# Context loads, folded keys, gain products and weight-group rounding moved in an eight-core two-layer transformer kernel

## The chip, the cores and the metric

The kernel runs on the 8 cores of one Trainium2 chip, once on each core, with no exchange between them. Each core has five engines with queues of their own, which execute in order: TensorE (PE, with its weight loads PEld), VectorE (DVE), ScalarE (ACT), GpSimd (POOL) and SyncE (SP, which here only issues DMAs). The metric is device microseconds of the slowest core.

## The reference

Two layers work on `x` (32 x 64 tokens of 256), with a context of the same shape. Each has a cross attention and a feed-forward part:

```python
x = x + L0_xattn(layernorm(x), ctx)   # 16 heads of 16; q, k, v, probabilities rounded to 8 bits
x = x + L0_ffn(layernorm(x))          # rows scaled by gains g1, g2, rounded to 8 bits; ternary w1, w2, w3
x = x + L1_xattn(layernorm(x), ctx)   # latent attention
x = x + L1_ffn(layernorm(x))          # ternary weights with one scale per 64 elements
```

```python
# L0_ffn
h = silu(linear_bit(x, w1, g1)) * linear_bit(x, w2, g2)
return linear_bit(h, w3, g3)
# linear_bit(x, w, g): xr = x * rsqrt(mean(x*x)) * g; scale each row by 127/max|xr|, round, times round(tanh(w/mean|w|))
# L1_xattn
kv_c = kv @ W_kvc                       # 64 wide
q_c = q @ W_dq                          # 96 wide
q_nope = q_c @ W_uq;  q_rope = rope(q_c @ W_qr)
k_nope = kv_c @ W_uk; k_rope = rope(kv_c @ W_kr); v = kv_c @ W_uv
scores = (q_nope . k_nope + q_rope . k_rope) * scale   # 16 heads, masked
out = softmax(scores) @ v @ W_o
# L1_ffn
gate, up = x @ ternary(w_gate_up)
out = rms_norm(silu(gate) * up) @ ternary(w_proj)
```

In the first layer's attention every query attends to the whole context (2048 keys); in the second layer's to the 64 keys of its own sequence.

## The kernel before, in words

Each core owns 4 of the 32 sequences, 256 rows of `x`, in two tiles of 128 (`NT` = 2), and computes keys and values of the whole context for itself. There are four stages, each a block with a barrier of the five engines at its end. Within a stage each engine's list is written out by hand, and semaphores join the lists; nothing is scheduled by a program.

1. `l0_keys_values`: context and weights are loaded; keys of four groups of 512 tokens (`keys(g)`: TensorE into `ps_k`, VectorE's rounding, ScalarE and GpSimd splitting them in bf16 parts), queries, values, and then TensorE turns 20 tiles (`turn(i)`) that VectorE moves to `kT`, `qT` when i is even and ScalarE when i is odd; then the values are rounded and turned. `total_weights` and `cut_weights` (ScalarE) make the first feed-forward part's ternary weights.
2. `l0_attention`: 32 rounds of scores, exponentials and weighted sums; the second layer's inputs are loaded meanwhile.
3. `l0_project_ffn`: the projection (`attended`), the first feed-forward part (gates in `gate_up`, `silu`, `h`, its product with the gain `hg`, the largest of it `hmax`, rounding to `h16`, the projection into `ps_y`), centring (`xc`) and the latent query `qc`. Into its gaps are put `fold_queries` (which folds the key's up-projection into the query's, `wqk`) and `fold_values`.
4. `l1_attention_ffn`: rope queries (`qr`) and latent queries (`qn`), `score(b)` for the 4 sequences, softmax (`shift`, `exp`, `divide`), `turn_probs`, `weigh`, `project`, then the last feed-forward part.

The ternary weights of that last part are made by GpSimd in six chunks of 128 x 1024. A chunk n needs `group_sums` and `group_scales` of it on VectorE, then `round_groups` (four operations) and `detour` (two) on GpSimd, then `turn_groups` on TensorE and `move_groups` on ScalarE into `wguT` (n < 4) or `wpT`. `make_groups` is `round_groups` and `detour`. Chunks 0 to 2 are made in stage 3, chunks 3 to 5 in stage 4:

```python
make_groups(k, pool, 3)
round_groups(k, pool, 4)
...
for b in range(BO - 1):
    if b + 1 in POOL_SHIFTS:
        shift(b + 1)
...
detour(k, pool, 4)
make_groups(k, pool, 5)
```

`project_h(t)`, the last product, needs all six chunks in place. `keep_warm` issues products nobody reads.

Of the kernel before, what the change touches and what calls it, by code (L numbers as in the profile page):

```python
# [13 lines left out]
ACT = mybir.ActivationFunctionType  # L14
# [92 lines left out]

def rsqrt(vec, link, y, v, tmp):
# [61 lines left out]
def start(k):  # L170
# [46 lines left out]
TURNED = 3  # L217
BIAS_ROWS = 65
# [3 lines left out]
def l0_keys_values(k):  # L222
# [50 lines left out]
    (xn_ready, x_turned, xT_ready, q_made, q_steps, q8_ready, q_rows_ready) = k.sems(  # L273
        "q", "xn_ready x_turned xT_ready q_made steps q8_ready rows_ready")
# [26 lines left out]
    with nc.Block() as block:  # L301
        @block.sync
        def _(sp):
# [23 lines left out]
        def _(pe):  # L327
# [49 lines left out]
            def turn(i):  # L377
# [32 lines left out]
            keep_warm(pe, ps_v[0][:, 0:P], k.ident16[:], k.ident16[:], 24)  # L410
# [25 lines left out]
        def _(act):  # L436
# [32 lines left out]

            act.wait_ge(bias_loaded, DMA)  # L470
# [26 lines left out]
            cut_weights(0)  # L497
            high(2)
# [16 lines left out]
            cut_weights(2)  # L515
# [27 lines left out]
        def _(vec):  # L543
            def queries():
                link = chain(vec, q_steps)
# [30 lines left out]
            def move_tiles(first, end):  # L576
                for i in range(first, end, 2):
# [31 lines left out]
            keys(1)  # L609
            keys(2)  # L610
# [104 lines left out]
def l1_begin(k):  # L715
# [8 lines left out]
    k.wqk = k.sb_later("wqk", [QC, H1, KVC])  # L724
# [1175 lines left out]
```

## Time and profile before

| | us |
|---|---|
| median of 3 runs | 278.3 (275.54 to 278.65) |
| the profiled execution | 279.24 |
| its slowest core's span (core 7) | 277.4 |
| spans of cores 0 to 7 | 273.0, 271.7, 273.6, 276.6, 270.1, 269.2, 276.1, 277.4 |
| busy on core 7: DVE, PE, ACT, POOL | 219.5, 209.9, 174.0, 164.4 |

The time is that of the slowest core and includes what lies before the first and after the last instruction, 1.84 us in the profiled execution (279.24 less 277.4). Core 7's stages begin at 0, 69.0, 167.4 and 213.8 us. Since the cores don't wait for each other, a change has to shorten every late core to shorten the time. The last store ends 2.1 us after the last VectorE instruction.

### The profile page before, as it was taken

Reading aid. Unit: us, or ns where it says so; the run is one execution under the profiler, and the core shown is the slowest. Engines: PE = TensorE matmul, PEld = TensorE weight load, DVE = VectorE, ACT = ScalarE, POOL = GpSimd, SP = SyncE. Lnnn points to the kernel's source line nnn. Section 1 sums busy time; section 2 is a strip of 40 time slices with the busy share of each in tenths; the row PEclk is TensorE's granted clock in tenths of the full one; section 3 lists DMA queues with packets and bytes.
Section 4 is the critical chain, followed back from the end, with each engine's and each line's share of the span. In section 5 each row is a group of like instructions: output and inputs, shape, how many; then the busy total and the mean of one; then the engine's idle time right before and its main releaser. Section 6 shows DMA issues by size and latency. Waiting matters only on the chain. (4 is left out here: it accounts for less than half of the span.)

```text
span 277.4 us, 5030 instructions; the slowest of 8 cores (269.2 to 277.4 us)
## 1 busy us (share of the span) xinstructions
PE 209.9 (76%) x1945; PEld 142.1 (51%) x1945; DVE 219.5 (79%) x445; ACT 174.0 (63%) x207; POOL 164.4 (59%) x115
## 2 busy tenths in 40 slices
PE   3589998847767678667657598845658999798795
PEld 3365675546234445445334465622435889464374
DVE  1668489794898999999999977759987548947685
ACT  3306858887699999999999954485512053445410
POOL 7006445500437788888887668769294995798000
PEclk9999899977897989999999977998795799999999
DMA  3998000000499960000000002000000000000001
GB/s 83 300 326 272 5 1 0 2 0 0 88 173 268 238 237 13 2 0 2 0 2 1 4 2 99 14 0 2 0 0 4 0 0 5 0 0 2 0 0 38
DMA packets 9908, 15.15 MB, mean 55 GB/s; under 512 B 1341, under 2 KB 7549, under 8 KB 9662
## 3 DMA queue, kind: packets, MB, share of 16 engines
q1 hardware_dynamic: 7550, 13.28, 16.4%
q0 software_dynamic: 2336, 1.57, 4.1%
q8 instruction: 15, 0.25, 0.4%
q14 instruction: 7, 0.06, 0.1%
HBM read 16.16 MB, written 0.26 MB: 59 GB/s over the span
## 5 line engine op out<-in xcount | busy, mean ns | idle before, releaser
L1021 DVE TENSOR_SCALAR_CACHE_REDUCE neg_scores<-ps_s,neg_q_step 128x1024 f32<-128x1024 f32 x64 | 80.2, 1278 | 3.5 <-PE ps_s L967 3.5
L1089 POOL TENSOR_SCALAR probsT<-words 128x2048 bf16<-128x2048 uint8 x31 | 58.5, 1897 | 22.4 <-ACT words L943 11.9
L1050 ACT ACTIVATE probs<-neg_scores,exp_bias 128x2048 uint8<-128x2048 f32 x32 | 63.9, 1999 | 3.5 <-DVE exp_bias L1026 3.4
L967 PE MATMUL ps_s<-kT,qT 128*128 128x512 bf16 x128 | 41.0, 411 | 3.1 <-DVE neg_scores L1021 1.6
L977 PE MATMUL ps_w<-ident,probs 128*128 128x128 bf16 x244 | 19.8, 226 | 23.8 <-DVE words L941 13.7
L977 PEld LDWEIGHTS ps_w<-ident,probs 128*128 128x128 bf16 x244 | 15.5, 101 | 36.8 <-issue 33.4
L991 PEld LDWEIGHTS ps_o<-v_int,probsT 128*128 128x128 bf16 x512 | 17.4, 98 | 11.1 <-POOL probsT L1089 2.8
L527 POOL TENSOR_TENSOR rest<-kf,parts 128x1024 f32<-128x1024 f32 x4 | 8.5, 2131 | 24.5 <-ACT parts L442 24.5
L342 PE MATMUL ps_k<-w_qkv,condT 128*128 128x256 f32 x64 | 18.6, 427 | 5.2 <-DMA condT<-in_condT 5.0
L943 ACT ACTIVATE words<-ps_w 128x1024 uint16<-128x1024 uint16 x20 | 20.4, 1018 | 2.9 <-PE ps_w L977 2.9
L674 POOL TENSOR_TENSOR g_hat<-g_w,g_inv 128x1024 bf16<-128x1024 bf16 x6 | 11.4, 1900 | 16.5 <-issue 9.4
L991 PE MATMUL ps_o<-v_int,probsT 128*128 128x16 bf16 x512 | 17.8, 170 | 3.0 <-POOL probsT L1089 1.5
L342 PEld LDWEIGHTS ps_k<-w_qkv,condT 128*128 128x128 f32 x64 | 12.5, 215 | 9.5 <-issue 7.3
L373 PE MATMUL ps_v<-condT,w_qkv 128*128 128x512 f32 x32 | 15.0, 613 | 0.0
L394 PE MATMUL ps_t<-ident,parts 128*128 128x128 bf16 x128 | 10.1, 249 | 5.5 <-DVE kT L579 4.5
L685 POOL TENSOR_TENSOR g_w<-g_w,g_hat 128x1024 bf16<-128x1024 bf16 x6 | 13.6, 2268 | 0.5
L684 POOL TENSOR_TENSOR g_hat<-g_hat,g_w 128x1024 bf16<-128x1024 bf16 x6 | 13.6, 2264 | 0.4
L967 PEld LDWEIGHTS ps_s<-kT,qT 128*128 128x128 bf16 x128 | 9.5, 101 | 7.0 <-DVE neg_scores L1021 3.8
L394 PEld LDWEIGHTS ps_t<-ident,parts 128*128 128x128 bf16 x128 | 9.3, 114 | 6.8 <-DVE kT L579 4.8
L562 DVE TENSOR_REDUCE ps_small<-ps_k 128x64 f32<-128x1024 f32 x4 | 4.9, 1230 | 9.2 <-PE ps_k L329 9.2
L529 POOL TENSOR_TENSOR parts<-rest,parts 128x1024 bf16<-128x1024 f32 x4 | 8.5, 2130 | 5.7 <-ACT parts L446 5.7
L1492 ACT ACTIVATE a_qn<-ps_aq 128x512 f32<-128x512 f32 x4 | 2.4, 598 | 14.9 <-PE ps_aq L1692 14.9
(296 smaller groups left out, 515.3 us busy)
## 6 DMA issues: line engine op xcount, KB each, us to landing
w_o<-in_W_oH SPq DMA_DIRECT2D x1, 2048.0 KB, 21.9
condT<-in_condT SPq DMA_DIRECT2D x3, 512.0 KB, 7.8
w<-in_L_ffn_w1T SPq DMA_DIRECT2D x1, 1024.0 KB, 11.1
w<-in_L_ffn_w2T SPq DMA_DIRECT2D x1, 1024.0 KB, 13.7
w<-in_L_ffn_w3T SPq DMA_DIRECT2D x1, 1024.0 KB, 17.2
g_w<-in_L_ffn_w_gate_up POOLq DMA_DIRECT2D x1, 1024.0 KB, 14.5
uqT<-in_W_uqT SPq DMA_DIRECT2D x1, 768.0 KB, 7.8
wqr<-in_W_qr_twice SPq DMA_DIRECT2D x1, 768.0 KB, 16.7
```

The source lines that it names most:

```text
L342: pe.matmul(ps_k[:, i, :], condT[:, b, tok], w[:, b, D:2 * D], start=(b == 0), stop=False)
L373: last = pe.matmul(ps_v[n % 2][:], w[:, b, 2 * D + c * P:2 * D + (c + 1) * P], condT[:, b, j * 512:(j + 1) * 512], start=(b == 0), stop=(b ...
L394: last = pe.transpose(ps_t[i % TURNED][:, a, :], rows[:, a, :], k.ident16[:])
L684: link(pool.tensor_tensor(hat, hat, w, ALU.subtract))
L685: pool.tensor_tensor(w, w, hat, ALU.add).then_inc(k.g_made, 1)
L943: eng.activation(to, source, ACT.Copy).then_inc(words_by_act, 1)
L967: last = pe.matmul(ps_s[m % SLOTS][:, j * 512:(j + 1) * 512], k.qT[:, t, h % 2, h // 2, :], k.kT[:, h // 2, cols], start=True, stop=True)
L977: last = pe.transpose(to, rows[:, b * P:(b + 1) * P], k.ident16[:])
L991: last = pe.matmul(k.ps_o[:, n * HD0:(n + 1) * HD0], probsT[:, n % BUFS, b, r, :], k.v_int[:, b, r, h * HD0:(h + 1) * HD0], start=(b + r = ...
L1021: vec.tensor_scalar(neg[:, n % NEGS, c * HALF:(c + 1) * HALF], ps_s[m % SLOTS][:], k.neg_q_step[:, t, h:h + 1], None, ALU.mult, ALU.min, a ...
L1050: act.activation(probs[:, n % BUFS, :], neg[:, n % NEGS, :], ACT.Exp, bias=bias[:, n % BUFS:n % BUFS + 1], scale=-1.0, accum_out=k.expsum[ ...
L1089: pool.tensor_scalar(probsT[:, n % BUFS], flat(words[:, n % WORD_BUFS]).bitcast(U8).rearrange("p (b n r) -> p b r n", r=2, n=P), 1.0, 0.0, ...
```

## The change

Stage 1. ScalarE's queue issues the two halves of the first context group, at the head of its list; SP issues the key weights ahead of `x`. The products that nobody reads are 18 of 512 columns instead of 24 of 128. Of the 20 turned tiles ScalarE moves eight (`TILES_BY_ACT`), VectorE twelve, which are put between the steps of the rounding of the values. ScalarE's `cut_weights(1)` and `(2)` are earlier.

Stage 3. The gains `g1`, `g2` are loaded in stage 2, and ScalarE copies them to PSUM (`ps_gains`). ScalarE's row rounding stands ahead of the moves of folded weights. `hg` is made by GpSimd in four halves (`gain(n)`), between the parts of chunk 1; `group_sums(2, 4)` stands after the second `h`. ScalarE loads the table of the root ahead of the squares, and centres (`centre`) instead of VectorE. `fold_queries` gives `wqk` turned, and `fold_keys` multiplies it with the latent keys into `kk`, in four parts.

Stage 4. `qn` and its products are gone: `score_latent(b)` multiplies `qc` with `kk` (two products of 512 columns), `score(b)` adds the rope part. `turn_groups(2)` stands after the last score, and ScalarE's `move_groups(2)` ahead of the first `exp`. Chunk 2's `detour` and chunk 3's `round_groups` are made ahead of the softmax, `detour(3)` and chunks 4 and 5 behind it, and all four probabilities are divided by GpSimd. VectorE sums chunks 4 and 5 at the head of the stage.

```diff
@@ stage 1
             sp.dma_start(bias[:], k.ins["bias_qk"]).then_inc(bias_loaded, DMA)
+            sp.dma_start(w[:, :, D:2 * D], k.ins["W_k"]).then_inc(wk_loaded, DMA)
             sp.dma_start(k.x[:], k.ins["x"].rearrange("(t p) d -> p t d", p=P)).then_inc(x_loaded, DMA)
-            sp.dma_start(w[:, :, D:2 * D], k.ins["W_k"]).then_inc(wk_loaded, DMA)
-            for sem, cols in ((cond_half_loaded, slice(0, GTOK // 2)), (cond_loaded[0], slice(GTOK // 2, GTOK))):
-                sp.dma_start(condT[:, :, cols], context[:, :, cols]).then_inc(sem, DMA)
...
-            keep_warm(pe, ps_v[0][:, 0:P], k.ident16[:], k.ident16[:], 24)
+            keep_warm(pe, ps_v[0][:], k.ident16[:], k.ident16[:].unsqueeze(1).to_broadcast([P, 4, P]), 18)
...
+            context = k.ins["condT"].rearrange("(b p) n -> p b n", p=P)
+            for sem, cols in ((cond_half_loaded, slice(0, GTOK // 2)), (cond_loaded[0], slice(GTOK // 2, GTOK))):
+                act.dma_start(condT[:, :, cols], context[:, :, cols]).then_inc(sem, DMA)
...
             cut_weights(0)
+            cut_weights(1)
...
@@ new functions
+def fold_keys(k, pe, a, to):
+
+    for i in range(2):
+        for r in range(2):
+            half = slice(r * KVC, (r + 1) * KVC)
+            last = pe.matmul(to[r][0:QC, i, :], k.wqk[half, 2 * a + i, :], k.kvT[half, r, :], start=True, stop=True)
+    last.then_inc(k.kk_made, 1)
+
+
+def move_keys(k, act, a, source):
+
+    act.wait_ge(k.kk_made, a + 1)
+    for r in range(2):
+        last = act.activation(k.kk[:, r, 2 * a:2 * a + 2, :], source[r][0:QC], ACT.Copy)
+    last.then_inc(k.kk_moved, 1)
...
@@ stage 3
+            act.wait_ge(k.gains_loaded, 2 * DMA)
+            act.wait_ge(rows_ready, NT)
+            act.activation(ps_gains, k.gains[:], ACT.Copy).then_inc(gains_ready, 1)
             root(0)
-            for a in range(EARLY_FOLDS):
-                move_folded(k, act, a, ps_vo[a % 2])
+            move_queries(k, act, 0, ps_qk[0])
             round_rows(0)
+            move_queries(k, act, 1, ps_qk[1])
+            move_rows(0)
             root(1)
-            move_rows(0)
...
-                vec.tensor_tensor(hg[:, t], flat(h[:, t]), gain3[:], ALU.mult).then_inc(hg_ready, 1)
...
+                    if n == 1:
+                        group_sums(k, vec, 2, 4)
+                        group_scales(k, vec, 2, 4)
...
+            def gain(n):
+                t, j = divmod(n, 2)
+                pool.wait_ge(h_ready, n + 1)
+                pool.tensor_tensor(hg[:, t, j * N2:(j + 1) * N2], h[:, t, j], gain3[:, j * N2:(j + 1) * N2], ALU.mult).then_inc(hg_ready, 1)
+
             make_groups(k, pool, 0)
-            pool.wait_ge(level_ready, 2 * NT)
-            make_groups(k, pool, 1)
+            ternary_groups(k, pool, 1)
+            pool.wait_ge(gain3_loaded, DMA)
+            gain(0)
+            gain(1)
+            scale_groups(k, pool, 1)
+            gain(2)
+            gain(3)
             pool.wait_ge(h16_ready, NT)
-            make_groups(k, pool, 2)
+            detour(k, pool, 1)
+            round_groups(k, pool, 2)
...
@@ stage 4, ScalarE
-            for g in range(G):
-                act.wait_ge(q_made, 3 * g + 3)
-                act.activation(qn[:, 2 * g:2 * (g + 1), :], ps_q[2][:], ACT.Copy).then_inc(nope_ready, 1)
-                if g == 1:
-                    move_groups(k, act, 2, ps_g4[0])
+            act.activation(k.unused[:], k.ones[:, 0:1], ACT.Exp)
+            move_groups(k, act, 2, ps_g4[0])
...
@@ stage 4, GpSimd
-            make_groups(k, pool, 3)
-            round_groups(k, pool, 4)
+            detour(k, pool, 2)
+            round_groups(k, pool, 3)
...
-            detour(k, pool, 4)
+            detour(k, pool, 3)
+            make_groups(k, pool, 4)
             make_groups(k, pool, 5)
@@ stage 4, TensorE
+            def score_latent(b):
+                keys = slice(b * S, (b + 1) * S)
+                if b == 2:
+                    pe.wait_ge(rope_ready, 2 * G)
+                for r in range(2):
+                    pe.matmul(ps_s[b][r * S:(r + 1) * S], k.qc[:, keys], k.kk[:, r, :, keys], start=True, stop=False)
...
+            score_latent(0)
+            score_latent(1)
             for b in range(BO):
+                if b >= 2:
+                    score_latent(b)
                 score(b)
-                if b == 1:
-                    turn_groups(k, pe, 3, ps_g4[1])
+            turn_groups(k, pe, 2, ps_g4[0])
...
+            gate_up(2)
+            turn_groups(k, pe, 4, ps_g4[1])
+            turn_h(1)
+            gate_up(3)
+            pe.wait_ge(hT_ready, 2)
+            turn_groups(k, pe, 5, ps_g4[1])
+            turn_h(2)
+            pe.wait_ge(k.g_moved, NR)
             project_h(0)
```

ScalarE at the head of stage 4, before: `a_qn` is the latent query, `wguT` a moved chunk, `a_ex` the exponential.

```order
111 L1488 UNCONDITIONAL_BRANCH
112 L1492 ACTIVATE a_qn<-ps_aq 128x512 x2
113 L708 ACTIVATE wguT<-ps_ap 128x4x2x128
114 L1492 ACTIVATE a_qn<-ps_aq 128x512 x2
115 L1498 ACT_TABLE_LOAD
116 L1498 ACTIVATE a_ex<-a_sm 128x512
117 L708 ACTIVATE wguT<-ps_ao 128x4x2x128
118 L1498 ACTIVATE a_ex<-a_sm 128x512
```

And in the changed kernel:

```order
131 L1589 ACT_TABLE_LOAD
132 L1589 ACTIVATE unused<-ones 128x1
133 L744 ACTIVATE wguT<-ps_ap 128x4x2x128 [waits g_turned]
134 L1594 ACTIVATE a_ex<-a_sm 128x512 [waits a1_shifted] x2
```

The first exponential now stands behind the move of chunk 2, which waits for TensorE's turn of that chunk. TensorE's list in the changed kernel, from the head of stage 4 (`ps_aq<-qc,wqr` rope queries, `kk,qc` the latent scores, `kT,a_qr` the rope scores, `ident,g_w` a chunk turned):

```order
204 L1772 UNCONDITIONAL_BRANCH
205 L1778 MATMUL ps_aq<-qc,wqr 128x256 x16
206 L1786 MATMUL ps_as<-kk,qc 64x512 x4
207 L1794 MATMUL ps_as<-kT,a_qr 64x64 x32
208 L1786 MATMUL ps_aq<-kk,qc 64x512 x2
209 L1794 MATMUL ps_aq<-kT,a_qr 64x64 x16
210 L1786 MATMUL ps_aq<-kk,qc 64x512 x2
211 L1794 MATMUL ps_aq<-kT,a_qr 64x64 x16
212 L736 MATMUL ps_ap<-ident,g_w 128x128 x8
213 L1802 MATMUL ps_ap<-ident,a_probs 128x128 x4
```

The chunk's turn has gone from between the first rope queries to behind all four scores. GpSimd's list in stage 3 of the changed kernel (`f_hg` the gain products; before, it held three whole chunks and nothing else):

```order
60 L698 TENSOR_TENSOR g_hat<-g_w,g_inv 128x1024
61 L699 TENSOR_SCALAR g_q<-g_hat 128x1024
62 L700 TENSOR_SCALAR g_hat<-g_q 128x1024
63 L1411 TENSOR_TENSOR f_hg<-f_h,gain 128x512 x2
64 L707 TENSOR_TENSOR g_hat<-g_hat,g_scale 128x1024
65 L1411 TENSOR_TENSOR f_hg<-f_h,gain 128x512 x2
66 L720 TENSOR_TENSOR g_hat<-g_hat,g_w 128x1024
67 L721 TENSOR_TENSOR g_w<-g_w,g_hat 128x1024
68 L698 TENSOR_TENSOR g_hat<-g_w,g_inv 128x1024
```

The last two operations of chunk 2 have gone to the head of stage 4 for it, the last two of chunk 3 and the first four of chunk 4 behind the softmax.

## Rows read from the trace of the kernel before

**Rows 1.** Cores of the profiled execution: span, mean granted TensorE clock.

```profile
core 3: 276.6 us, clock 0.926
...
core 7: 277.4 us, clock 0.920
```

**Rows 2.** Core 7, stages 3 and 4: length, busy PE, PEld, DVE, ACT, POOL, PEclk, DMA share, GB/s.

```profile
167.40:213.80 46.40, 31.64 (x184) 19.54 (x184) 37.77 (x88) 21.97 (x36) 31.73 (x18) 0.83 0.05 17
213.80:277.40 63.60, 56.16 (x492) 41.71 (x492) 42.44 (x97) 20.67 (x33) 35.84 (x23) 0.96 0.02 5
```

**Rows 3.** Core 7, timeline of stage 1: start us, us, engine, instruction, [idle before <-releaser].

```profile
4.17 1.09 SPq L314 DMA_DIRECT2D condT<-in_condT  x2
...
10.33 2.04 PE L342 MATMUL ps_k<-w_qkv,condT 128*128 128x256 f32 x4 [5.04 <-DMA condT<-in_condT]
...
66.74 2.00 ACT L468 ACTIVATE tern<-w,w_inv 128x2048 int8<-128x2048 f32 x1
```

**Rows 4.** Core 7, timeline of stage 3, same columns.

```profile
168.54 2.28 DVE L656 TENSOR_REDUCE g_inv<-g_w 128x32 f32<-128x2048 bf16 x1
...
170.58 1.05 POOL L676 TENSOR_SCALAR g_hat<-g_q 128x1024 bf16<-128x1024 int8 x1
170.85 0.81 DVE L664 TENSOR_SCALAR g_scale<-g_inv 128x32 bf16<-128x32 f32 x1
...
174.33 0.42 DVE L1247 TENSOR_TENSOR x<-ps_fh,x 128x256 f32<-128x256 f32 x1 [2.01 <-DMA gain<-in_L_ffn_g]
...
177.74 0.22 DVE L1264 RECIPROCAL f_inv<-f_step 128x1 f32<-128x1 f32 x2
...
179.91 1.09 ACT L1184 ACTIVATE f_rounded<-f_xg,consts,f_inv 128x256 f32<-128x256 f32 x2
...
192.60 2.53 DVE L1284 TENSOR_TENSOR f_hg<-f_h,gain 128x1024 f32<-128x1024 f32 x1
...
196.79 0.23 DVE L1290 RECIPROCAL f_hinv<-f_hstep 128x1 f32<-128x1 f32 x2
...
204.35 3.40 DVE L1311 TENSOR_SCALAR f_xc<-x,mv_ln 128x256 f32<-128x256 f32 x2
```

**Rows 5.** Core 7, timeline of stage 4, same columns.

```profile
222.07 1.89 PE L1688 MATMUL ps_aq<-qc,wqr 96*128 96x256 f32 x8
...
231.28 0.62 PE L700 MATMUL ps_ao<-ident,g_w 128*128 128x128 bf16 x8
...
231.69 0.63 ACT L1498 ACTIVATE a_ex<-a_sm 128x512 f32<-128x512 f32 x1 [2.34 <-DVE a_sm L1571]
232.22 1.01 ACT L708 ACTIVATE wguT<-ps_ao 128x1024 bf16<-128x1024 bf16 x1
...
240.80 1.99 PE L1725 MATMUL ps_as<-wvo,a_oT 128*128 128x256 f32 x8 [0.69 <-ACT a_oT L1506]
...
244.88 1.90 POOL L674 TENSOR_TENSOR g_hat<-g_w,g_inv 128x1024 bf16<-128x1024 bf16 x1
...
253.29 2.18 POOL L685 TENSOR_TENSOR g_w<-g_w,g_hat 128x1024 bf16<-128x1024 bf16 x1
...
266.96 3.62 PE L1762 MATMUL ps_ax<-wpT,h_hT 128*128 128x256 f32 x16
```

**Rows 6.** Core 7, PE alone, in stretches: length, PE busy, PEclk, DMA share, GB/s.

```profile
188.90:191.90 3.00, 0.07 (x1) 0.94 0.00 0
191.90:194.00 2.10, 2.03 (x10) 0.50 0.00 0
...
227.30:231.20 3.90, 3.90 (x129) 1.00 0.01 4
```

**Rows 7.** Core 3, timeline: first key product, stage 4's first GpSimd instruction, first exponential.

```profile
11.40 2.05 PE L342 MATMUL ps_k<-w_qkv,condT 128*128 128x256 f32 x4 [6.11 <-DMA condT<-in_condT]
...
215.42 1.90 POOL L674 TENSOR_TENSOR g_hat<-g_w,g_inv 128x1024 bf16<-128x1024 bf16 x1 [3.71 <-POOLq L1167]
...
230.81 0.63 ACT L1498 ACTIVATE a_ex<-a_sm 128x512 f32<-128x512 f32 x1 [2.34 <-DVE a_sm L1571]
```

More of the change, by code:

```diff
@@ L105, in vec_chain, with pool_chain, link @@
     return link
+def pool_chain(k, pool):
+    def link(*several):
+        for ins in several:
+            k.pool_count += 1
+            ins.then_inc(k.pool_steps, 1)
+        pool.wait_ge(k.pool_steps, k.pool_count)
+    return link
 def rsqrt(vec, link, y, v, tmp):
@@ L190, in _ @@
         def _(pool):
-            link = chain(pool, ident_steps)
+            link = pool_chain(k, pool)
             pool.memset(k.ones[:], 1.0)
@@ L454, in move_tiles @@
             def move_tiles(first, end):
-                for i in range(first + 1, end, 2):
+                for i in (m for m in TILES_BY_ACT if first <= m < end):
                     act.wait_ge(tile_turned, i + 1)
@@ L544, in queries @@
             def queries():
-                link = chain(vec, q_steps)
+                link = vec_chain(k, vec)
                 vec.wait_ge(q_made, 1)
@@ L576, in move_tiles @@
             def move_tiles(first, end):
-                for i in range(first, end, 2):
+                for i in (m for m in range(first, end) if m not in TILES_BY_ACT):
                     vec.wait_ge(tile_turned, i + 1)
@@ L618, in _ @@
             largest_values(2)
+            first = GROUP_TILES[2]
+            move_tiles(first, first + 1)
             largest_values(3)
@@ L790, in load @@
             sp.dma_start(dst[:], k.ins[name]).then_inc(k.vo_loaded, DMA)
+        for dst, name in ((k.gains[:, 0, :], "L0_ffn_g1"), (k.gains[:, 1, :], "L0_ffn_g2")):
+            sp.dma_start(dst, k.ins[name].partition_broadcast(P)).then_inc(k.gains_loaded, DMA)
     def clear(self, pool):
@@ L796, in mask @@
     def mask(self, pool):
-        k, link, shape = self.k, chain(pool, self.mask_steps), [P, BO, S]
+        k, link, shape = self.k, pool_chain(self.k, pool), [P, BO, S]
         pool.wait_ge(self.mask_loaded, 2 * DMA)
@@ L853, in fold_queries @@
     pe.wait_ge(k.qk_loaded, 3 * DMA)
-    for h in range(H1 // 2):
-        last = pe.matmul(to[:, h, :], k.uqT[:, j * (H1 // 2) + h, :], k.ukT[:, j * (H1 // 2) + h, :], start=True, stop=True)
+    for n in range(H1 // 2):
+        p, r = divmod(n, 2)
+        h = j * (H1 // 2) + n
+        last = pe.matmul(to[r * KVC:(r + 1) * KVC, p, :], k.ukT[:, h, :], k.uqT[:, h, :], start=True, stop=True)
     last.then_inc(k.qk_made, 1)
@@ L1352, in _ @@
                 fold_queries(k, pe, j, ps_qk[j])
-            for a in range(EARLY_FOLDS):
-                fold_values(k, pe, a, ps_vo[a % 2])
             pe.wait_ge(k.tern_ready, NW)
@@ L1419, in _ @@
             last.then_inc(qc_made, 1)
-            warm(4)
+            pe.wait_ge(k.kk_moved, 3)
+            fold_keys(k, pe, 3, ps_kk[KEYS_TO[3]])
             for t in range(NT):
```

198 lines of the change are left out of this document (110 added, 88 removed).

## The prediction

> **What bounds the kernel now.** I read the table of cores first: the time is that of the slowest, and two are level, core 7 with 277.4 us and core 3 with 276.6 [rows 1], so an edit must shorten both. Then the busy table by stage [rows 2]: no engine fills stage 3 (DVE 37.8 of 46.4 us), while TensorE fills 56.2 of 63.6 in stage 4. Then the timelines. Stage 3 is a chain (projection, gates, `h`, its largest element, rounding, projection, centring) that passes from engine to engine: what counts there is what stands ahead of a link on its engine. Stage 4 is TensorE's list, with GpSimd's chunks beside it: the last chunk is ready at 255.5 (253.29 + 2.18), 11.5 us before `project_h(0)` at 266.96 [rows 5]. Counted from the stage's head (213.8 on core 7), the first exponential is at 17.9, `project(0)` at 27.0, `project_h(0)` at 53.2. On core 3, whose TensorE is at full clock there, the exponential is at 15.4 (230.81 less 215.42) and the stage takes 61.2 (276.6 less 215.42) instead of 63.6 [rows 1, 7].
>
> **Stage 1.** The context halves are issued 4.17 us into the span, and the first key product waits 5.04 us for them [rows 3]. Issued at the head of ScalarE's queue, which I put at 2.5, they gain at most 1.67; `x` lands later for it, behind the key weights, and holds the queries that `keys(1)` comes behind. At the end the weight cut of 2.00 us at 66.74 [rows 3] leaves the tail, and the tiles move between the steps of VectorE's rounding, which stays full. I take −1.0 on core 7, and −2.0 on core 3, whose first key product started 1.1 later (11.40 [rows 7]); bounds +0.5 (everything waits for `x`) and −3.5 (1.67 and nearly all of the 2.00).
>
> The same transfers are only cut up otherwise between two issuing queues. The Trainium skill, "DMA: Bandwidth & Descriptors", section "Issuing engines are not separate DMA queues", says that both run on the same 16 DMA engines and that a second issuer saves only the time of issuing, which speaks against more than that 1.67.
>
> **Stage 3, the gains.** VectorE's addition at 174.33 waits 2.01 us for the load of the gains [rows 4], which the change puts into stage 2: −2.0; next in line is the projection's product, done at 172.3. ScalarE rounds the rows at 179.91, though their factor is there at 177.96 (177.74 + 0.22) [rows 4]: the moves of folded weights stand ahead. Put behind, another −1.9. So the first rounding comes at 8.6 instead of 12.5.
>
> **Stage 3, `hg`.** VectorE's two products, 2.53 us for the second tile [rows 4], go to GpSimd as four of half the size. No such row exists: its 128x512 products in fp32 in the softmax are the nearest, with the 1.04 that its 128x1024 conversion takes too [rows 4] as their price. The two for the first tile end before the second tile's `h`; of the second tile, the last `h` and one or two products of 1.04 lie on the chain, where 2.53 lay. The later rows then move from −3.9 to about −4.3 at `f_hinv` (196.79 less 167.4 is 29.4; now 25.1).
>
> **Stage 3, centring.** VectorE's 3.40 for two tiles [rows 4] becomes two ScalarE operations of 128x256. I take 0.55 each (half of the 1.09 of L1184 for two such [rows 4]): −2.3, less some 0.6 for the hand-over between engines, −1.7. Moving keys ahead of it costs +0.9. `fold_keys` costs TensorE 8 passes of 256 columns each time: between 8 x 0.12 and 8 x 0.24 (1.89 by 8 [rows 5]), 1.0 to 1.9. TensorE has idle stretches for it, and at the upper end I let 1.2 through. Sum for core 7: −4.3 −1.7 +0.9 = −5.1; for core 3 I take −4.6, since its mean clock is higher [rows 1] and part of the gain is TensorE's slow time. Bounds −6 (the keys hidden too) and −2.
>
> **Stage 4, the head.** VectorE now sums two chunks: 2.28 us, the length of L656 at 168.54 [rows 4], where one takes about half. The scale operation behind it (L664) took 0.81 at 170.85 and ended with GpSimd's conversion (170.58 + 1.05) [rows 4]. After the change GpSimd begins with `detour(2)`, 4.4 us of two operations without a gap (2.18 for its second [rows 5], taken twice), so I expect L664 to hold to 4.4 and the first rope product at 5.0, where it was at 2.4 (+2.6). TensorE fills its two buffers by 1.8 and waits 3.8 for it.
>
> The Trainium skill, "SBUF — State Buffer", section "Who interferes with whom", calls the port pair that VectorE and GpSimd share an exclusive lock, held for the whole instruction. The trace agrees for L664 (0.81, ended together with GpSimd's operation), and by that rule an operation of GpSimd that is twice as long holds it twice as long. Without the rule the first rope product would be at 2.9, and the stage 2.1 us shorter.
>
> **Stage 4, the products.** Each pair of heads takes four passes of 256 columns: 1.89 for eight [rows 5], so some 0.93 a pair, as the ends overlap: the last pair ends at 5.65 + 6 x 0.93 = 11.2. Then the scores. Two whole ones fill 3.90 us of TensorE [rows 6], so the rope half is about 0.95 each; the latent part is four passes of 512 columns in two halves of the array, between 0.96 (the halves together) and 1.7 (one behind the other). I take 0.96, since the 3.90 has its products in such halves too, and they fit only if two run together. Four scores: 7.6, to 18.8. Turn of chunk 2, 0.62, move 1.01 [rows 5]: since ScalarE's move stands ahead of the first exponential and the turn behind all four scores, the exponential comes at 20.5. It was at 17.9 on core 7 and 15.4 on core 3. The halved scores don't help it: its own input would be there at 16.
>
> **Stage 4, the end.** All four divisions on GpSimd save 0.6, and `project(0)` comes at 29.05, 2.05 later than on core 7 before. Into TensorE's list ahead of `project_h(0)` go the turns of chunks 4 and 5 (0.6 each) and the wait for the last move (1.0), with 0.2 of hand-over: +2.4. So `project_h(0)` is at 53.2 + 2.05 + 2.4 = 57.7. GpSimd gives nearly the same: from the last division's end at 29.6 it has `detour` 4.4 and two whole chunks of 10.6 (244.88 to 255.47 [rows 5]), to 55.2, and with turn and move 57.0. The rest is as before, so the stage takes 63.6 + 4.5 = 68.1 on every core: +4.5 on core 7 and +6.9 on core 3.
>
> **The clock.** TensorE's wait of 3.8 us is new. After 3.00 us with 0.07 of work at 188.9, the granted clock fell from 0.94 to 0.50 of full speed (1.2 GHz) [rows 6]. I expect the same behind this wait, for a part of the rope products: up to +2.4 more, of which I take 1.4 on core 3 and 1.2 on core 7.
>
> **Sum.** Core 3: 276.6 −2.0 −4.6 +6.9 +1.4 = 278.3. Core 7: 277.4 −1.0 −5.1 +4.5 +1.2 = 277.0. The profiled execution lies 1.84 above its span (279.24 less 277.4) and 0.94 above the median of 278.3; so 278.3 + 1.84 − 0.94 = 279.2, in words: nothing gained, since stage 4 gives back what stage 3 saves. Changes under 2%, 5.6 us, can't be told from none here.
>
> **Rivals.**
> - *Stage 4 loses little* (faster). If GpSimd's detour doesn't hold VectorE, the first rope product is at 2.9 and everything behind 2.1 earlier, without the clock's fall. Stage 4 then costs +4.8 on core 3; with −3.5 in stage 1 and −6 in stage 3, core 3 has 271.9 and core 7 less, so the time is 272.8; with less from the early stages up to 276. For it speaks that L664 is small; against it the row in which it ended with GpSimd's operation. The whole gain needs all three at their good ends.
> - *TensorE stays at 1.2 GHz through queries and scores* (slower). The queries pace each other over VectorE and leave TensorE gaps; if the wait at the head and these gaps keep the clock at half, a pair takes 1.87, not 0.93, so 6 x 0.94 = 5.6 more, and the scores up to 7.6 more if none of them is fast again. From the point where the half clock lasts into the scores (over 5 us), the 1.4 becomes 7: core 3 at 284, the time 285. For it: the granted 0.50 in [rows 6]; against it the 1.00 at 227.3 [rows 6], in the same part of the stage.
> - *Stage 3's gain is lost behind GpSimd* (slower within 2%). The four products of `hg` stand between GpSimd's chunk operations of up to 2.2 us, and VectorE's maximum and the rounding wait for them. If each tile waits for one more such operation and VectorE is held by it, stage 3 gives 2 instead of 4.6: core 3 at 280.9, the time 281.8. For it: one queue in order. Against it: the order puts them right behind the operations that end when `h` does.
> - *GpSimd's late chunks are the bound.* They have 0.7 to spare; if VectorE holds some of the 14 operations left (4.4 + 10.6 + 10.6 us), as L664 was held, the end comes up to 3 later: 281.5.
>
> **Chances.** The sum 0.48 (276 to 281), rival one 0.19, half clock 0.16, stage 3 lost 0.12, chunks 0.05. The range leaves out half of the first rival's far end and the far end of the second: 271 to 286. Faster than 272.7 (2%): 0.17, the good end of rival one and of stage 1's and stage 3's bounds. Slower than 283.9: 0.18, rival two and the tail of the last. Within: 0.65.
>
> **What would show it.** Right: the gains' wait gone and `f_hinv` at about 25 in stage 3; at stage 4's head L664 ending with GpSimd's second operation, the first `a_qr` at 5; the chunk's move right ahead of the first exponential, at 20 to 21; the last chunk done at 55; `project_h(0)` at 57 to 58. Wrong: the first `a_qr` below 3.5, a granted clock of 0.5 in the scores, `hmax` waiting for GpSimd by over 1 us, or stage 1 shorter by over 2.

## The result, and the profile after

The changed kernel takes 282.36 us (median of 4 runs, 280.58 to 283.3) against 277.41 (275.54 to 278.65) for the kernel before: a ratio of 1.0177, 95% interval 1.0125 to 1.0228. It is slower, by 1.3 to 2.3%; whether the loss is over 2% stays unclear. Some executions of every kernel here are a few per cent slower, with a lower granted clock on one die: the ratios leave them out, the medians don't, and the profiled executions of experiment 5 and of the first kernel of experiments 6 to 8 are of that kind. The forecast was 279.2 in a range of 271 to 286. The time fits the range; the parts of the sum did less well. First the cores of the profiled execution (282.99 us): span and mean granted clock.

```profile
core 3: 281.0 us, clock 0.892
...
core 7: 276.7 us, clock 0.932
```

Core 7 (276.7) stands where core 3 was before (276.6), and core 3 is 4.4 us later than that. Core 7's stages 3 and 4, with the columns of [rows 2]:

```profile
167.85:206.20 38.35, 27.49 (x204) 16.18 (x205) 30.06 (x86) 26.78 (x49) 31.08 (x20) 0.96 0.05 14
206.20:276.70 70.50, 55.03 (x364) 37.25 (x364) 42.30 (x96) 18.44 (x30) 40.90 (x26) 0.90 0.01 4
```

Stage 3 is 8.0 us shorter (46.4 to 38.35), stage 4 is 6.9 longer (63.6 to 70.5). Taken over all cores, by the first GpSimd instruction of each stage:

| | before | changed |
|---|---|---|
| stage 2 begins (mean of 8) | 69.9 | 70.7 |
| stage 2 takes (mean) | 97.0 | 97.4 |
| stage 3 takes (mean) | 44.3 | 38.5 |
| stage 4 takes (median; core 3) | 62.1; 61.2 | 71.1; 74.6 |

**Stage 1.** Core 3's timeline, the answer to [rows 3, 7]:

```profile
2.52 0.96 ACTq L488 DMA_DIRECT2D condT<-in_condT  x2
...
10.11 1.13 PE L353 MATMUL ps_k<-w_qkv,condT 128*128 128x256 f32 x4 [1.40 <-DMA w_qkv<-in_W_k]
...
11.30 0.75 DVE L151 BATCH_NORM_STATS2 stats_ln<-x 128x6 f32<-128x256 f32 x2 [3.85 <-DMA x<-in_x]
12.08 0.68 DVE L623 TENSOR_TENSOR bias_parts<-bias_rest,bias_mid 1x512 bf16<-1x512 f32 x1
...
12.82 0.28 PE L340 MATMUL ps_k<-bias_parts,ones 65*128 65x256 bf16 x1 [1.58 <-DVE bias_parts L623]
...
19.30 1.10 PE L372 MATMUL ps_v<-w_qkv,xT 128*128 128x256 f32 x4 [0.78 <-ACT xT L502]
```

The halves are issued at 2.52, and the first key product starts at 10.11 instead of 11.40. But it runs into a bias product that waits for `bias_parts`, which stands on VectorE behind the statistics of `x`, and `x` is there only at 11.3. The queries are made at 19.30. In the mean of the eight cores the first key product comes 0.6 earlier than in the kernel before (9.5 after 10.1), the first bias product 0.4 later (12.3 after 11.9), the queries 1.4 later (18.9 after 17.6), and the keys of the second group 2.1 later (21.9 after 19.9).

**Stage 3.** Core 7, the answer to [rows 4]:

```profile
171.66 0.42 DVE L1327 TENSOR_TENSOR x<-ps_fh,x 128x256 f32<-128x256 f32 x1 [2.66 <-PE ps_fh L1441]
...
175.18 1.09 ACT L1248 ACTIVATE f_rounded<-f_xg,consts,f_inv 128x256 f32<-128x256 f32 x2 [1.36 <-DVE f_inv L1344]
...
183.96 1.27 DVE L688 TENSOR_SCALAR g_scale<-g_inv 128x32 bf16<-128x32 f32 x1
185.27 1.81 DVE L689 TENSOR_SCALAR g_scale<-g_scale 128x32 bf16<-128x32 bf16 x1
...
188.25 2.50 POOL L1411 TENSOR_TENSOR f_hg<-f_h,gain 128x512 f32<-128x512 f32 x2 [1.20 <-DVE f_h L1362]
...
192.42 0.22 DVE L1374 RECIPROCAL f_hinv<-f_hstep 128x1 f32<-128x1 f32 x2
...
200.22 0.90 ACT L1267 ACTIVATE f_xc<-x,f_minus_mean 128x256 f32<-128x256 f32 x2
```

From the stage's head (167.85): addition at 3.8 (before 6.9), rounding at 7.3 (12.5), `f_hinv` at 24.6 (29.4), centring 0.90 for both tiles instead of 3.40.

**Stage 4.** Core 7, the answer to [rows 5]:

```profile
206.21 2.12 POOL L720 TENSOR_TENSOR g_hat<-g_hat,g_w 128x1024 bf16<-128x1024 bf16 x1 [0.83 <-POOLq L1233]
206.32 2.29 DVE L680 TENSOR_REDUCE g_inv<-g_w 128x32 f32<-128x2048 bf16 x1 [0.71 <-PEq L1233]
208.41 2.12 POOL L721 TENSOR_TENSOR g_w<-g_w,g_hat 128x1024 bf16<-128x1024 bf16 x1
208.64 1.92 DVE L688 TENSOR_SCALAR g_scale<-g_inv 128x32 bf16<-128x32 f32 x1
...
211.14 1.22 DVE L1655 TENSOR_TENSOR a_qr<-ps_aq,q_tab 128x512 f32<-128x512 f32 x2
211.82 8.23 PE L1778 MATMUL ps_aq<-qc,wqr 96*128 96x256 f32 x24 [3.63 <-DVE a_qr L1655]
...
224.34 0.69 DVE L1667 TENSOR_TENSOR a_sm<-a_sm,a_top 128x512 f32<-128x512 f32 x1
...
227.96 1.02 ACT L744 ACTIVATE wguT<-ps_ap 128x1024 bf16<-128x1024 bf16 x1 [20.27 <-PE ps_ap L736]
228.88 1.14 ACT L1594 ACTIVATE a_ex<-a_sm 128x512 f32<-128x512 f32 x2
...
231.64 1.11 PE L1802 MATMUL ps_ap<-ident,a_probs 128*128 128x128 f32 x4 [3.71 <-POOL a_probs L1767]
...
238.76 1.99 PE L1813 MATMUL ps_as<-wvo,a_oT 128*128 128x256 f32 x8 [0.69 <-ACT a_oT L1602]
...
261.74 2.12 POOL L721 TENSOR_TENSOR g_w<-g_w,g_hat 128x1024 bf16<-128x1024 bf16 x1
...
266.18 3.72 PE L1851 MATMUL ps_ax<-wpT,h_hT 128*128 128x256 f32 x16 [0.71 <-ACT wpT L747]
```

The reader is to see two waits of TensorE, 3.63 at the head and 3.71 in the softmax, and what holds each. `L688` begins at 208.64 and ends at 210.56, with GpSimd's second detour operation (210.53). The first exponential's input is ready at 225.03, and it starts at 228.88, behind the move of chunk 2. TensorE alone on core 7, in the columns of [rows 6]:

```profile
208.20:211.80 3.60, 0.00 (x0) 0.79 0.00 0
211.80:217.80 6.00, 5.98 (x16) 0.56 0.00 0
222.00:226.00 4.00, 4.00 (x102) 1.00 0.01 4
226.00:236.00 10.00, 5.12 (x54) 0.74 0.00 0
```

After the first wait the clock is at half for most of 6 us, and it falls again in the softmax.

### The profile page after: what moved, and what is told of

It reads as the page before. It is cut to its first block and busy times, and to the rows that moved or that the text cites. A ratio compares the mean times of both kernels' runs of the same rounds, so it can differ in the third digit from the quotient of the medians.

```text
span 281.0 us, 4818 instructions; the slowest of 8 cores (274.0 to 281.0 us)
## 1 busy us (share of the span) xinstructions
PE 214.7 (76%) x1831; PEld 136.8 (49%) x1831; DVE 213.8 (76%) x444; ACT 174.8 (62%) x214; POOL 168.9 (60%) x120
## 5 line engine op out<-in xcount | busy, mean ns | idle before, releaser
L1148 POOL TENSOR_SCALAR probsT<-words 128x2048 bf16<-128x2048 uint8 x31 | 58.5, 1897 | 23.1 <-ACT words L1002 11.9
L1026 PE MATMUL ps_s<-kT,qT 128*128 128x512 bf16 x128 | 42.5, 421 | 3.5 <-DVE neg_scores L1080 2.4
L1036 PE MATMUL ps_w<-ident,probs 128*128 128x128 bf16 x244 | 21.2, 236 | 21.0 <-DVE words L1000 14.2
L1036 PEld LDWEIGHTS ps_w<-ident,probs 128*128 128x128 bf16 x244 | 16.9, 106 | 34.5 <-issue 31.0
L1050 PEld LDWEIGHTS ps_o<-v_int,probsT 128*128 128x128 bf16 x512 | 17.6, 98 | 11.8 <-POOL probsT L1148 2.8
L1002 ACT ACTIVATE words<-ps_w 128x1024 uint16<-128x1024 uint16 x20 | 20.3, 1017 | 3.8 <-PE ps_w L1036 3.8
L353 PE MATMUL ps_k<-w_qkv,condT 128*128 128x256 f32 x64 | 16.1, 382 | 1.5 <-DMA w_qkv<-in_W_k 1.4
L720 POOL TENSOR_TENSOR g_hat<-g_hat,g_w 128x1024 bf16<-128x1024 bf16 x6 | 12.8, 2134 | 5.2 <-DVE f_h L1380 4.1
L1778 PE MATMUL ps_aq<-qc,wqr 96*128 96x256 f32 x32 | 10.7, 506 | 4.7 <-DVE a_qr L1655 3.6
L744 ACT ACTIVATE wguT<-ps_ap 128x1024 bf16<-128x1024 bf16 x1 | 1.0, 1024 | 20.8 <-PE ps_ap L736 20.8
L353 PEld LDWEIGHTS ps_k<-w_qkv,condT 128*128 128x128 f32 x64 | 10.9, 190 | 5.1 <-DMA w_qkv<-in_W_k 1.9
L409 PE MATMUL ps_t<-ident,parts 128*128 128x128 bf16 x128 | 9.0, 225 | 4.2 <-DVE kT L598 2.9
L1832 PE MATMUL ps_aq<-wguT,h_parts 128*128 128x512 bf16 x36 | 11.7, 436 | 0.0
```

The costliest lines, as they stand in the source:

```text
L353: pe.matmul(ps_k[:, i, :], condT[:, b, tok], w[:, b, D:2 * D], start=(b == 0), stop=False)
L720: link(pool.tensor_tensor(hat, hat, w, ALU.subtract))
L1002: eng.activation(to, source, ACT.Copy).then_inc(words_by_act, 1)
L1026: last = pe.matmul(ps_s[m % SLOTS][:, j * 512:(j + 1) * 512], k.qT[:, t, h % 2, h // 2, :], k.kT[:, h // 2, cols], start=True, stop=True)
L1036: last = pe.transpose(to, rows[:, b * P:(b + 1) * P], k.ident16[:])
L1050: last = pe.matmul(k.ps_o[:, n * HD0:(n + 1) * HD0], probsT[:, n % BUFS, b, r, :], k.v_int[:, b, r, h * HD0:(h + 1) * HD0], start=(b + r = ...
```

## The experiments

In what follows a stage's length is the median of the profiled execution's eight cores, and ratios are to the kernel before on the same chip. Edits are against the changed kernel.

**1. The sums away from the head.**

```diff
 vec.wait_ge(k.query_loaded, 2 * DMA)
-group_sums(k, vec, 4, NR)
-group_scales(k, vec, 4, NR)
...
     divide(b)
+group_sums(k, vec, 4, NR)
+group_scales(k, vec, 4, NR)
```

> The changed kernel, with VectorE's sums and scales of chunks 4 and 5 moved from the head of stage 4 behind the softmax. Theory (the hold at the head and the fall of the clock behind it cost 5.4 us): the first rope product starts about 1.1 into the stage, TensorE doesn't wait there and stays at full clock, the first exponential comes at about 18 instead of 23.2, the stage is 5 shorter and the time near 277.5 (ratio to before 1.000). Rival (the exponential is late because of its place in the list, not because of the head): the exponential gains under 2, the time over 281.

Measured: 277.05 us, ratio 0.9952 (0.9913 to 0.999). Stage 4 is 64.55, 6.5 shorter than the changed kernel's 71.05. Core 7, where the stage begins at 207.26:

```profile
207.27 7.78 PE L1778 MATMUL ps_aq<-qc,wqr 96*128 96x256 f32 x32 [1.07 <-PEq L1233]
...
223.88 1.14 ACT L1594 ACTIVATE a_ex<-a_sm 128x512 f32<-128x512 f32 x2
```

All 32 passes run through in 7.78 us, and the exponential comes at 16.6. The first theory stands, with 1.1 more than its 5.4. The edit takes away the sums themselves (2.29) and the hold of `L688` together; of the hold alone the rows show 1.7 (1.92 against 0.18 where GpSimd rests).

**2. The turn of chunk 2 ahead of the scores.**

```diff
+turn_groups(k, pe, 2, ps_g4[0])
 score_latent(0)
 score_latent(1)
...
-turn_groups(k, pe, 2, ps_g4[0])
 turn_probs(0)
```

> The changed kernel, with TensorE's turn of chunk 2 put ahead of the latent scores instead of behind the last score, so that ScalarE's move of it no longer holds the first exponential. Theory: the exponential follows the first shift, at about 19.6 instead of 23.2 of the stage, scores of two sequences lie beside the softmax as before, and the stage is 3 to 4 shorter: the time near 279 (ratio 1.005). Rival (GpSimd's chunks behind the softmax are the bound): under 1 gained.

Measured: 278.08 us, ratio 1.0029 (0.9996 to 1.0062), stage 4 67.75, 3.3 shorter. On core 3 the exponential is at 19.3 (224.21 less 204.88) and waits for its own input alone. So 3.3 is the price of the move ahead of the exponential and of its turn behind all four scores.

**3. Products nobody reads in the wait at the head.**

```diff
+if g == 1 and m == 0:
+    keep_warm(pe, ps_o0[:], k.ident16[:], k.ident16[:].unsqueeze(1).to_broadcast([P, 4, P]), 16)
 need(pe, rope_ready, 2 * g + m - 1)
```

> The changed kernel with 16 products of 512 columns that nobody reads, ahead of the third pair of rope queries, in TensorE's wait of 3.6 us at the head of stage 4. It isolates the price of the clock: theory says that the granted clock stays at full, the pairs take 0.9 instead of up to 1.9, and the exponential comes 2.4 to 2.8 earlier, the time about 279.8. Rival: the clock falls anyway, or what is gained is lost in the softmax; within 0.8 of 282.4.

Measured: 280.94 us, ratio 1.0119 (1.0077 to 1.0162), stage 4 68.15, 2.9 shorter. TensorE alone on core 7 (stage 4 begins at 205.9):

```profile
206.80:211.50 4.70, 4.56 (x22) 1.00 0.01 3
211.50:217.00 5.50, 5.46 (x24) 1.00 0.00 0
226.00:236.00 10.00, 5.32 (x12) 0.66 0.00 0
```

The exponential is at 20.3 on core 7 (226.20 less 205.93), 2.4 earlier. The wait itself stays, filled, and the clock stays at full, so of the 6.5 of the first experiment about 2.9 is the clock and the rest the wait. The time, 280.94, lies between the two forecasts: of the 2.9 in the stage about 1.6 is left in the time (1.0119 against 1.0177, of 277). The softmax keeps its fall: 0.66 there.

**4. Stage 1 as before.** The whole function of stage 1 is put back.

> The changed kernel with the whole of stage 1 as in the kernel before (context halves on SP, 24 small products, tiles by turns, weight cuts late). The prediction's term says that the change of stage 1 is worth 1 to 2, so this kernel would be 1 to 2 slower than the changed one, near 283.9. Rival, from the two traces' stage starts, which scatter by 2 in both directions: no difference beyond 1.

Measured: 278.83 us, ratio 1.0028 (0.9992 to 1.0064): against the changed kernel's 1.0177, *faster* by 1.5%. Both the prediction's term and the rival of "no difference" miss. Stage 2 begins at 68.1 (mean), where the three other kernels of the same chip, with the new stage 1, have 70.7, 70.3 and 70.4. Core 0:

```profile
6.19 0.74 DVE L151 BATCH_NORM_STATS2 stats_ln<-x 128x6 f32<-128x256 f32 x2
...
17.05 1.10 PE L374 MATMUL ps_v<-w_qkv,xT 128*128 128x256 f32 x4 [0.78 <-ACT xT L496]
```

The statistics of `x` are 5 us earlier and the queries 2.3 earlier than in the changed kernel's core 3, though the first key product, at 10.06, is level. In the mean of the cores the keys of the second group come at 19.8 and not at 21.9.

**5. Only `x` ahead of the key weights again.**

```diff
+sp.dma_start(k.x[:], k.ins["x"].rearrange("(t p) d -> p t d", p=P)).then_inc(x_loaded, DMA)
 sp.dma_start(w[:, :, D:2 * D], k.ins["W_k"]).then_inc(wk_loaded, DMA)
-sp.dma_start(k.x[:], k.ins["x"].rearrange("(t p) d -> p t d", p=P)).then_inc(x_loaded, DMA)
```

> The changed kernel with x issued ahead of the key weights on SP, as before; the context halves stay on ScalarE's queue. Putting stage 1 back whole made it 2.3 shorter. Theory (x landed 4 late, and held the split of the bias on VectorE and the queries): VectorE's first statistics at 6 to 7 instead of 10.5, the queries and the second group of keys 3 earlier, the time near 279.5 (ratio 1.007). Rival (the context halves or the tiles at the end of the stage are the cause): over 281.5.

Measured: 281.22 us, ratio 1.0035 (0.9999 to 1.007), below the 1.007 that was expected. Stage 2 begins at 68.1. The sign that was named didn't come: the first statistics are at 9.1 in the mean, not at 6 to 7, and the first key product is later (10.7 against 9.5). But the queries are at 17.5 (18.9 in the changed kernel) and the keys of the second group at 19.8 (21.9), as with the whole old stage 1. So this one exchange is the whole loss of stage 1, it goes through the queries and the second group of keys, and of the moved context halves, tiles and weight cuts nothing is left to see.

**6 to 8. The edits together.** The two edits of stage 4; these with `x` first; these with stage 1 as before.

> Both edits of stage 4 together: VectorE's sums of chunks 4 and 5 behind the softmax, and TensorE's turn of chunk 2 ahead of the latent scores. Alone they made stage 4 64.5 and 67.6 long on most cores (70.5 to 71.2 in the changed kernel). Theory: the waits lie one behind the other (the head first, then the exponential), so the gains add: first exponential at 13, stage 4 at 60.5 to 61.5, the time near 273.5 (ratio 0.983). Rival: GpSimd's 25.6 us of chunks behind the softmax become the bound and hold the stage at 63 or more, time over 275.5.

> Both edits of stage 4, and x ahead of the key weights. If all three terms add: 271 to 271.5 (ratio 0.976). If x first gives nothing: as with both alone.

> Both edits of stage 4, with the whole of stage 1 as before. If all terms add: stage 2 begins near 68.1 instead of 70.5, the time near 271 (ratio 0.974). Against x first alone it tells whether the moved context halves, tiles and weight cuts bring anything: by the prediction 1 to 2 more with them than here, by the trace of the beginning nothing.

Measured: 273.38 us, ratio 0.9802 (0.9749 to 0.9856), stage 4 61.5; 270.08 us, ratio 0.9696 (0.9625 to 0.9767), stage 4 61.6; 269.77 us, ratio 0.9679 (0.9625 to 0.9733), stage 4 61.8. The two gains of stage 4 were 6.5 and 3.3 alone and make 9.5 together: they add, as two waits in a row should, and the rival of GpSimd's chunks (over 275.5) is out. Stage 2 begins at 67.6 and 67.8 in the last two: no difference between a whole old stage 1 and `x` first. Core 7 of the second, stage 4 from 201.44:

```profile
209.07 0.61 PE L736 MATMUL ps_ap<-ident,g_w 128*128 128x128 bf16 x8
...
209.72 1.02 ACT L744 ACTIVATE wguT<-ps_ap 128x1024 bf16<-128x1024 bf16 x1 [6.80 <-PE ps_ap L736]
...
214.71 0.63 ACT L1594 ACTIVATE a_ex<-a_sm 128x512 f32<-128x512 f32 x1 [3.96 <-DVE a_sm L1665]
...
218.23 0.66 PE L1802 MATMUL ps_ap<-ident,a_probs 128*128 128x128 f32 x4 [1.22 <-POOL a_probs L1767]
```

The exponential is at 13.3, waits for its own input alone, and TensorE waits 1.22 in the softmax instead of 3.71. All three beat the kernel before, the first by 2.0%, the other two by 3.0 and 3.2%; against the changed kernel that is 3.7, 4.7 and 4.9%, by the ratios.

**9. Chunk 3's detour ahead of the softmax**, added to the kernel with `x` first.

```diff
 detour(k, pool, 2)
-round_groups(k, pool, 3)
+make_groups(k, pool, 3)
...
-detour(k, pool, 3)
 make_groups(k, pool, 4)
```

> Both edits of stage 4 and x first, and beside them chunk 3's detour (4.4 us of GpSimd) ahead of the softmax, where GpSimd waits 4.17 us. There are 21.2 us of chunks behind the softmax then instead of 25.6. Theory (TensorE's list sets the end, and the last chunk is in place 0.7 before it is wanted): the last chunk 4 earlier, stage 4 unchanged within 0.5 (60.8 to 61.7), ratio 0.970. Rival (late chunks bound): 2 to 4 shorter, ratio 0.96.

Measured: 271.68 us, ratio 0.978 (0.9679 to 0.9882), an interval that holds the 0.9696 of the kernel without it. Stage 4 is 62.2, 0.5 longer. On core 1, where stage 4 begins at 200.17:

```profile
215.52 1.04 POOL L1760 TENSOR_TENSOR a_sm<-a_sm,a_top 128x512 f32<-128x512 f32 x1
...
225.97 1.90 POOL L698 TENSOR_TENSOR g_hat<-g_w,g_inv 128x1024 bf16<-128x1024 bf16 x1 [2.00 <-DVE g_inv L690]
...
245.26 2.12 POOL L721 TENSOR_TENSOR g_w<-g_w,g_hat 128x1024 bf16<-128x1024 bf16 x1
...
251.75 3.72 PE L1850 MATMUL ps_ax<-wpT,h_hT 128*128 128x256 f32 x16 [0.71 <-ACT wpT L747]
```

The last chunk is done at 47.2, where it was at 48.8 (250.26 less 201.44), and the last product starts at 51.6, where it started at 51.1. Since the sums of chunks 4 and 5 stand behind the softmax, GpSimd waits 2.00 for them and gets only part of its 4.4 back. Its first operation of the softmax, right behind the detour, starts at 15.4 (215.52 less 200.17) instead of 14.7 (216.13 less 201.44), which fits the 0.5. GpSimd's late chunks don't set the end.

**10 to 12. Three edits of stage 3, undone one at a time.** The products of `h` with the gain back on VectorE; centring back on VectorE; g1 and g2 loaded at the head of stage 3.

```diff
+vec.tensor_tensor(hg[:, t], flat(h[:, t]), gain3[:], ALU.mult).then_inc(hg_ready, 2)
...
-gain(0)
-gain(1)
 scale_groups(k, pool, 1)
-gain(2)
-gain(3)
```

```diff
-for t in range(NT):
-    centre(t)
...
-vec.tensor_scalar(minus_mean[:, cols[t]], k.norm2["mv"][:, t, 0:1], -1.0, None, ALU.mult).then_inc(mean_ready, 1)
+vec.tensor_scalar(flat(xc[:, t]), k.x[:, t, :], k.norm2["mv"][:, t, 0:1], None, ALU.subtract).then_inc(centred, 1)
```

> The changed kernel with the products of h and the gain back on VectorE (one of 128x1024 for each tile, the first ahead of the sums of chunks 2 and 3). Read by the length of stage 3, 38.36 on most cores. By the prediction's step it gets 0.5 to 3 longer, more than 1.5 only because the sums now stand behind the first product. If the products on GpSimd hold up VectorE's maximum, it gets shorter.

> The changed kernel with the centring back on VectorE. By the prediction's step (3.40 for two tiles there against 1.1 and a hand-over): stage 3 longer by 1.7, 40.1. If the 3.40 was waiting for GpSimd, the length depends on what GpSimd does there, anything from 0 to 2.

> The changed kernel with g1 and g2 loaded at the head of stage 3 instead of in stage 2. By the prediction's step (the addition waited 2.01 for them): stage 3 longer by 2, 40.4; the copy to PSUM comes behind the landing and may make it 2.6. If other work hides the load: under 0.5.

The whole times are 284.54, 289.65 and 283.86 us, of three, one and one executions, too few to compare: in the 289.65, TensorE's clock on cores 6 and 7 was 0.80 and 0.81 in the mean. Measured, stage 3 in place of 38.4, of one execution each: 39.85 (39.0 to 41.0), 40.1 (39.5 to 41.5) and 38.7 (38.3 to 44.6). The products are worth 1.5 and the centring 1.7, where the prediction had 0.4 and 1.7. Core 0 of each of these two:

```profile
182.87 1.83 DVE L1366 TENSOR_TENSOR f_hg<-f_h,gain 128x1024 f32<-128x1024 f32 x1
...
189.61 1.23 DVE L1366 TENSOR_TENSOR f_hg<-f_h,gain 128x1024 f32<-128x1024 f32 x1
```

```profile
200.54 1.90 POOL L698 TENSOR_TENSOR g_hat<-g_w,g_inv 128x1024 bf16<-128x1024 bf16 x1
...
200.76 2.96 DVE L1392 TENSOR_SCALAR f_xc<-x,mv_ln 128x256 f32<-128x256 f32 x2
```

The product that took 2.90 and 2.53 for the two tiles before takes 1.83 and, where GpSimd rests, 1.23; the centring beside GpSimd takes 2.96, where it took 3.40. Loading late costs nothing on half the cores (38.3 to 38.6 on cores 1, 5, 6 and 7), but core 0 has 40.7, and on core 3 the gains land late and stage 3 takes 44.6:

```profile
171.31 0.42 DVE L1325 TENSOR_TENSOR x<-ps_fh,x 128x256 f32<-128x256 f32 x1 [2.66 <-PE ps_fh L1441]
...
174.49 0.75 DVE L1333 SCALAR_TENSOR_TENSOR f_xg<-x,mv_ln,ps_o 128x512 f32<-128x512 f32 x1 [1.65 <-ACT ps_o L1269]
```

In this kernel the addition no longer waits for the load, only the product behind it does, and not for `gain3`. The delay on core 3 is 1.65, but the stage is 6.2 longer: TensorE's granted clock in it is 0.81. So the 2.01 of before is a price of where and for what VectorE waited, more than of the load's place.

## Why the prediction was right or wrong

**Stage 1, −1.0 and −2.0: wrong in sign.** The trace showed 5.04 us of waiting for the context, and the step took the context as what the stage wants. It named `x` landing later, and the queries and `keys(1)` behind it, but only as the upper bound, priced at +0.5. Same-chip runs give +2.3 (70.5 against 68.1), and experiment 5 shows that the order of `x` and the key weights is all of it. The price was the failure: the queries came 1.4 later and the second group of keys 2.1. Not named at all was the split of the bias, which stands behind the statistics of `x` on VectorE and which the first bias product needs. On core 3 itself stage 2 began 1.7 earlier than in the profile before, near the −2.0: two single executions of one core differ by as much.

**Stage 3, −5.1 and −4.6: right direction, too small.** It is −8.0 on core 7 and −7.5 on core 3. `f_hinv` came at 24.6, forecast 25.1; the centring gave its 1.7. Up to `f_hinv` the steps are not those of the sum, though. On core 3 before, the addition didn't wait for the gains, came at 5.5 of the stage, and the rounding was as late as on core 7, at 12.3:

```profile
175.04 0.42 DVE L1247 TENSOR_TENSOR x<-ps_fh,x 128x256 f32<-128x256 f32 x1 [0.67 <-PE ps_fh L1349]
...
181.83 1.08 ACT L1184 ACTIVATE f_rounded<-f_xg,consts,f_inv 128x256 f32<-128x256 f32 x2
```

The rounding followed ScalarE's last move of folded weights (181.34 to 181.94), so the 2.01 of waiting is no term of its own there. And the gain products, priced at 1.04 each for a gain of 0.4, took 1.25 each and were still worth 1.5 against the ones on VectorE, with the sums of chunks 2 and 3 behind the first of those (experiment 10). The missing part of the sum is behind `f_hinv`: 17.0 us before on core 7 (46.4 less 29.4), 13.8 now, where −0.8 was forecast. Before, TensorE's clock in the stage was 0.83 [rows 2], now 0.96, and the 0.9 charged for the moves of keys doesn't show. Behind `f_hinv` the cores whose clock had been 0.70 to 0.80 there (1, 2 and 4 to 7) gained 3.2 to 3.6, those with 0.9 (0 and 3) 2.1 and 2.9; now it is 1.00 on all but one. That fits the clock as a part of the gain. Over the whole stage cores 0, 1, 4 and 5 (42.7 to 43.2 before) gained only 4.1 to 4.5; on 4 and 5 `f_hinv` had been at 25.3 already. All end near 38.4: the change also takes away what made cores differ. How much of it is the clock and how much the order was not tried apart.

**Stage 4, the head, +2.6: right.** The first `a_qr` came at 4.9, forecast 5.0, `L688` held to the end of GpSimd's second operation. The 6.5 of experiment 1 is the price of sums and hold together, with the clock; the hold by itself was not tried.

**Stage 4, the exponential and the end.** Forecast 20.5 and 1.2 to 1.4 for the clock, measured 22.7 on core 7 and 23.2 on cores 0 and 3 (230.95 less 207.72; 229.68 less 206.44). The latent scores took 1.94 for two, the 0.96 each that was chosen. The clock at the head cost 2.9 (experiment 3) where 1.2 to 1.4 was taken, and 2.4 stood as its most. Then a second wait, not in the sum: with the exponential behind all four scores TensorE has nothing to do in the softmax, waits 3.71 and goes at 0.74. `project(0)` came at 32.6, forecast 30.3 with the clock's 1.2. From there to `project_h(0)` it took 27.4, forecast 28.65: of the 2.4 charged for the turns and the move about 1.2 showed. `project_h(0)` is at 60.0 (266.18 less 206.2), where 57 to 58 was named as the sign. Stage 4: 70.5 on core 7, forecast 69.3.

**Core 3's tail, not in the sum.** Cores 2 and 3 took 74.5, 3.5 more than the others. TensorE alone on core 3:

```profile
246.00:281.00 35.00, 30.37 (x141) 0.81 0.02 8
```

And on core 7:

```profile
246.00:276.70 30.70, 24.69 (x132) 1.00 0.03 9
```

The clock stays at 0.81 to the end, between the two levels and the same in every 2 us, where core 7 has full clock from 246 on. That puts core 3 at 281.0 and not at 277.5; without it core 5, with 279.1, would be the slowest. It came in the profiled executions of six of the fourteen kernels (the changed one and those of experiments 1, 4, 5, 10 and 11), on two neighbouring cores or on cores 0 to 3, and on none of the eight in the profiled execution with both edits and `x` first. What decides it stays open; no run was made for it.

**The rivals.** The half clock through the scores didn't happen (1.00 at 222). Gain of stage 3 lost behind GpSimd: the scale operations were held (1.27 and 1.81), as that rival has it, and the last two `h` came behind them, at 19.6 (187.45 less 167.85); but stage 3 gave more, not less. The chunks as the bound: in the changed kernel the last chunk is done at 57.7 (261.74 + 2.12, less 206.2; named: 55), and TensorE's turn of it starts at 58.2 (264.42 less 206.2), behind products that fill TensorE until then; experiment 9 shows the same of the kernel with both edits.

In sum, core 3: 276.6, stage 1 and 2 −1.4, stage 3 −7.5, stage 4 +13.4, together 281.1. The forecast had −2.0, −4.6 and +8.3: a stage 3 sized too small by 2.9 and a stage 4 too small by 5.1 (3.5 of it the tail) cancelled in part. That the time came out only 3 us above the forecast is therefore partly luck. That stage 4 gives back what stage 3 saves was right, and experiments 1, 2 and 6 show the two places; but it gives back more, and the forecast of nothing gained met a loss of 1.3 to 2.3%.

## What to carry to other kernels

When a load is moved ahead of another, follow the one that now lands later through every engine's list to the last thing queued behind it; the wait that the profile shows at the front may not be the one that counts. Before a cheap step (a sum, a move of finished weights) goes to the head of a stage or ahead of a chain, ask what stands behind it there: two such places cost 6.5 and 3.3 us here, and moving each by a few lines, with `x` loaded first again, turned a kernel 1.8% slower into one 3% faster. A new wait of TensorE can cost twice, once as time and once as the clock of what follows: the 3.6 us here cost another 2.9. And read a step's waits on more than one core: the load that core 7 waited for didn't hold core 3.

## What the runs showed of the hardware

- A VectorE operation of 128x32 elements (`L688`) took 0.18 us where GpSimd rested (in the kernel of experiment 10), 1.92 beside GpSimd's detour, and a 128x1024 product of fp32 1.23 alone, 2.5 to 2.9 beside GpSimd's chunks. The rule quoted in the prediction, an exclusive lock on a port pair (the Trainium skill, "SBUF — State Buffer", section "Who interferes with whom"), agrees with the first: the 1.92 ended 0.03 after GpSimd's operation (210.56 and 210.53). Of the product the rows show only that it is slower beside GpSimd. The unheld 0.18 us stands in this row:

```profile
186.93 0.18 DVE L688 TENSOR_SCALAR g_scale<-g_inv 128x32 bf16<-128x32 f32 x1
```

- GpSimd's 128x512 product of fp32 took 1.25 (2.50 for two), not the 1.04 of the softmax's.
- The moved context halves gave the first key product 1.3 on core 3 and 0.6 in the mean of the cores, and stage 1 nothing. That agrees with the Trainium skill, "DMA: Bandwidth & Descriptors", section "Issuing engines are not separate DMA queues", as the prediction read it: under the 1.67 of earlier issue.
